# Attention sums: scan factors and product weights in PSUM, maxima in four buffers, searches between gathers

**Trace summary.** How to read it: one execution, slowest core, us unless ns; L and a number is a source line. 1 busy time by engine, 2 the same in 40 slices (tenths; PEclk the granted TensorE clock), 3 DMA queues, 4 the chain that set the end, 5 groups by cost and what they waited for, 6 DMA issues and landing times. The chain is left out here.

```text
span 16901.6 us, 153867 instructions
## 1 busy us (share of the span) xinstructions
PE 5598.7 (33%) x31198; PEld 5138.7 (30%) x31199; DVE 6588.5 (39%) x9884; ACT 4957.1 (29%) x10070; POOL 9685.1 (57%) x8608
## 2 busy tenths in 40 slices
PE   1000000000000266666630000789545445555554
PEld 0000000000000155555520000789544444355543
DVE  6802003666300466666656665430223223311212
ACT  0000001333200122222223332000266665366664
POOL 2875777888877288888840001000177776277775
PEclk9999999999999766767665555889766666665565
DMA  3345333333200244444433333558433333322224
GB/s 83 66 110 160 108 108 105 134 136 135 68 2 4 53 137 138 139 135 138 138 107 135 134 131 102 179 190 272 138 79 79 80 80 68 83 53 53 53 53 47
DMA packets 1106708, 1779.94 MB, mean 105 GB/s; under 512 B 635695, under 2 KB 762991, under 8 KB 1054229
## 3 DMA queue, kind: packets, MB, share of 16 engines
q1 hardware_dynamic: 752852, 1006.32, 18.8%
q0 software_dynamic: 281168, 503.54, 13.7%
q10 hardware_dynamic: 72432, 267.06, 4.0%
HBM read 1116.21 MB, written 658.11 MB: 105 GB/s over the span
## 5 line engine op out<-in xcount | busy, mean ns | idle before, releaser
L1373 POOL DMA_INDIRECT mean_rows<-nodes,mean_slot_index x1728 | 1634.4, 946 | 2162.9 <-DMA mean_slot_index<-top_index 1636.4
L2183 POOL DMA_INDIRECT build_rows<-gat_rows,top_src x1612 | 2226.0, 1381 | 541.5 <-issue 491.0
L807 POOL DMA_INDIRECT rec_s<-top_sorted_s,top_index x1616 | 2200.1, 1361 | 492.2 <-issue 492.2
L1373 POOL DMA_INDIRECT relate_rows<-nodes,relate_slot_index x1728 | 1633.8, 946 | 870.3 <-issue 525.6
L2252 PE MATMUL build_ps<-build_col_hot,build_row_hot 128*128 128x128 f32 x8160 | 1715.6, 389 | 1071.3 <-SPq L2159 963.0
L692 POOL DMA_INDIRECT place_rows<-gat_rows,top_src x1616 | 1715.0, 1061 | 492.7 <-issue 492.7
L2252 PEld LDWEIGHTS build_ps<-build_col_hot,build_row_hot 128*128 128x128 f32 x8160 | 1559.4, 278 | 1227.5 <-issue 1198.4
L1161 PE MATMUL carry_ps<-top_ident,top_tail 128*128 128x128 f32 x2 | 0.9, 448 | 5547.4 <-PEq L180 5547.4
L1161 PEld LDWEIGHTS carry_ps<-top_ident,top_tail 128*128 128x128 f32 x2 | 0.4, 182 | 5547.7 <-issue 5547.7
L1493 PE MATMUL mean_ps_sum<-mean_msg,mean_hot 128*128 128x192 f32 x3456 | 1079.2, 500 | 1199.0 <-ACT mean_msg L1417 1193.4
L1493 PEld LDWEIGHTS mean_ps_sum<-mean_msg,mean_hot 128*128 128x128 f32 x3456 | 1006.3, 315 | 1271.7 <-issue 1271.7
(11 more groups left out here) (399 smaller groups left out, 12052.7 us busy)
## 6 DMA issues: line engine op xcount, KB each, us to landing
spread_chunks<-blocks SPq DMA_DIRECT2D x686, 448.0 KB, 4.1
states<-attend_out SPq DMA_DIRECT2D x202, 1088.0 KB, 4.9
attend_rows<-gat_nat SPq DMA_DIRECT2D x202, 1056.0 KB, 7.2
blocks<-build_stage ACTq DMA_DIRECT2D x301, 512.0 KB
gat_nat<-place_rows ACTq DMA_DIRECT2D x202, 528.0 KB, 2.8
gat_nat<-build_rows SPq DMA_DIRECT2D x372, 198.0 KB
mean_rows<-in_edge_attr SPq DMA_DIRECT2D x864, 64.0 KB
gat_nat<-build_rows SPq DMA_DIRECT2D x124, 264.0 KB
```

What stands on the lines that cost most here:

```text
L807: nc.gpsimd.indirect_dma_start(k.rec_s.rearrange("p t r -> (p t) r"), At(k.index[:, col:col + 1], 0), k.sorted["s"][:, col, :], None).then ...
L1373: nc.gpsimd.indirect_dma_start(gathers[:, s, t, :], None, table, At(slot_index[:, s, t:t + 1], 0)).then_inc(gathered[s], 16)
L2183: nc.gpsimd.indirect_dma_start(rows[:, s, c, :], None, k.gat_rows, At(k.src[:, col:col + 1], 0)).then_inc(gathered[s], 16)
```

**Timings so far.**

| | us |
|---|---|
| median of 3 runs | 16890.73 (16884.18 to 16902.9) |
| the profiled execution's own time | 16903.37 |
| its span in the profile | 16901.6 |
| GpSimd busy | 9685.1 (57%) |
| VectorE busy | 6588.5 (39%) |
| ScalarE busy | 4957.1 (29%) |
| the scans of `attend` (L1108), both passes | 976.2 |
| the products of `attend` (L1103), both passes | 764.6 |
| the copies out of `attend` (L1044), both passes | 799.9 |

**Computes.**

```python
feat = (h @ W).reshape(n_nodes, H, Dh)
el = jnp.sum(feat * al[None], axis=-1)
er = jnp.sum(feat * ar[None], axis=-1)
e = jax.nn.leaky_relu(el[src] + er[dst], NEG_SLOPE)
m = jax.ops.segment_max(e, dst, num_segments=n_nodes)
ex = jnp.exp(e - m[dst])
s = jax.ops.segment_sum(ex, dst, num_segments=n_nodes)
a = ex / jnp.maximum(s[dst], 1e-20) * ew
out = jax.ops.segment_sum(a[:, :, None] * feat[src], dst, num_segments=n_nodes)
```

**Change tried.** The scan factors `fade` and the product weights `exw` move from SBUF to PSUM. The maxima `best` get four buffers in place of two, and the wait for the copy that frees one reaches four groups back in place of two. In `place_and_gather` the 49 searches, in one block before, are issued one by one, each ahead of a group of eight gathers of the second half.

```diff
--- before.py
+++ after.py
@@ -697,12 +697,13 @@
 
             pool.wait_ge(kept, 32)
             pool.wait_ge(ranked, 1)
-            for w in range(REAL_WIN):
-                if w >= 2:
-                    pool.wait_ge(looked, w - 1)
-                nc.gpsimd.indirect_dma_start(seen[w % 2][:], None, k.dsts, At(owner_i[:, w:w + 1], 0)
-                                             ).then_inc(sought[w % 2], 16)
             for g in range(groups // 2, groups):
+                w = g - groups // 2
+                if w < REAL_WIN:
+                    if w >= 2:
+                        pool.wait_ge(looked, w - 1)
+                    nc.gpsimd.indirect_dma_start(seen[w % 2][:], None, k.dsts, At(owner_i[:, w:w + 1], 0)
+                                                 ).then_inc(sought[w % 2], 16)
                 gather(g)
 
         @block.tensor
@@ -973,13 +974,14 @@
         raw = m.sb("raw", [P, 2, HEADS, CG])
         reset = m.sb("reset", [P, 2, HEADS, CG + 1])
         score = m.sb("score", [P, 2, HEADS, CG + 1])
-        best = m.sb("best", [P, 2, HEADS, CG + 1])
+        best = m.sb("best", [P, 4, HEADS, CG + 1])
         drop = m.sb("drop", [P, 2, HEADS, CG])
         gap = m.sb("gap", [P, 2, HEADS, CG + 1])
         under = m.sb("under", [P, 2, HEADS, CG])
-        fade = m.sb("fade", [P, R_GAT, CG + 1])
+        ps_fade = m.ps("fade", [P, 5 * 512])
+        fade = ps_fade[:, 0:R_GAT * (CG + 1)].rearrange("p (f j) -> p f j", j=CG + 1)
         work = m.sb("work", [P, 2, R_GAT, CG + 1])
-        exw = m.sb("exw", [P, 2, CG, HEADS])
+        exw = m.ps("exw", [P, 2, CG, HEADS])
         told, chain, asked, raised, faded, summed, taken, copied = (
             m.sem(x) for x in ("told", "chain", "asked", "raised", "faded", "summed", "taken", "copied"))
         loaded = [m.sem(f"loaded{s}") for s in range(3)]
@@ -1040,7 +1042,7 @@
                 act.wait_ge(summed, g + 1)
                 if g >= 2:
                     act.wait_ge(stored[b], g // 2 * 16)
-                nc.scalar.copy(out[:, b, :, R_GAT:ROW].rearrange("p j h -> p h j"), best[:, b, :, 1:CG + 1])
+                nc.scalar.copy(out[:, b, :, R_GAT:ROW].rearrange("p j h -> p h j"), best[:, g % 4, :, 1:CG + 1])
                 nc.scalar.copy(out[:, b, :, 0:R_GAT].rearrange("p j f -> p f j"), work[:, b, :, 1:CG + 1]
                                ).then_inc(copied, 1)
 
@@ -1072,20 +1074,21 @@
                                               k.keep[:, cols].unsqueeze(1).broadcast_to([P, HEADS, CG]), -1.0, BIG,
                                               ALU.add, ALU.mult))
                 if g:
-                    c.did(nc.vector.tensor_copy(score[:, b, :, 0], best[:, 1 - b, :, CG]))
+                    c.did(nc.vector.tensor_copy(score[:, b, :, 0], best[:, (g - 1) % 4, :, CG]))
                 else:
                     c.did(nc.vector.memset(score[:, b, :, 0], -BIG))
                 c.wait()
                 c.step(nc.vector.scalar_tensor_tensor(score[:, b, :, 1:CG + 1], raw[:, b], SLOPE, raw[:, b],
                                                       ALU.mult, ALU.max))
-                if g >= 2:
-                    v.wait_ge(copied, g - 1)
-                c.step(nc.vector.tensor_tensor_scan(flat(best[:, b]), flat(reset[:, b]), flat(score[:, b]), 0.0,
+                if g >= 4:
+                    v.wait_ge(copied, g - 3)
+                top = best[:, g % 4]
+                c.step(nc.vector.tensor_tensor_scan(flat(top), flat(reset[:, b]), flat(score[:, b]), 0.0,
                                                     ALU.add, ALU.max))
                 if g >= 2:
                     v.wait_ge(faded, g - 1)
-                c.did(nc.vector.tensor_sub(drop[:, b], best[:, b, :, 0:CG], best[:, b, :, 1:CG + 1]))
-                c.step(nc.vector.tensor_sub(under[:, b], score[:, b, :, 1:CG + 1], best[:, b, :, 1:CG + 1]))
+                c.did(nc.vector.tensor_sub(drop[:, b], top[:, :, 0:CG], top[:, :, 1:CG + 1]))
+                c.step(nc.vector.tensor_sub(under[:, b], score[:, b, :, 1:CG + 1], top[:, :, 1:CG + 1]))
                 nc.vector.scalar_tensor_tensor(gap[:, b, :, 1:CG + 1], drop[:, b], 0.0, reset[:, b, :, 1:CG + 1],
                                                ALU.min, ALU.add).then_inc(asked, 1)
 
@@ -1105,7 +1108,7 @@
                                             over(exw[:, b], DH)))
                 v.sem_inc(taken, 1)
                 v.wait_ge(faded, g + 1)
-                nc.vector.tensor_tensor_scan(flat(work[:, b]), flat(fade[:]), flat(work[:, b]), 0.0,
+                nc.vector.tensor_tensor_scan(flat(work[:, b]), flat(fade), flat(work[:, b]), 0.0,
                                              ALU.mult, ALU.add).then_inc(summed, 1)
 
             scores(0)
@@ -1118,7 +1121,7 @@
             v.wait_ge(summed, CGROUPS)
             b, at = (CGROUPS - 1) % 2, COLS_REAL - (CGROUPS - 1) * CG
             c.did(nc.vector.tensor_copy(k.tail[:, 0:R_GAT], work[:, b, :, at]))
-            c.step(nc.vector.tensor_copy(k.tail[:, R_GAT:ROW], best[:, b, :, at]))
+            c.step(nc.vector.tensor_copy(k.tail[:, R_GAT:ROW], best[:, (CGROUPS - 1) % 4, :, at]))
 
 
 def attention_carry(nc, k, name):
```

**Effect.** New time over old: 0.9315, so faster.

The changed kernel takes 15731.94 us (median of four runs, 15724.91 to 15737.55) against 16887.46 us before (median of four runs, one more than in the table of the time before): ratio 0.9315, 95% interval 0.9299 to 0.9331, so 6.9% faster. The profiled execution took 15737.55 us, its span is 15735.7 us, 1165.9 us less than before.

The account below looks back on a forecast made before the run. GpSimd was taken to bound placing and the first attention pass, the group cycle the second. Gains of 120 + 600 + 410 = 1130 us gave 15760 us, shaded to 15790, range 15600 to 16200.

Parts of the forecast that it names:

- The three terms of the sum: Gains forecast for the placing stage, first and second attention pass: 120 + 600 + 410 = 1130 us.
- The scatters: First attention pass: with one operand in PSUM the stall goes, 1616 scatters take about 2036 us instead of 2691; about 600 us gained.
- A rival: First pass, both tiles back in SBUF: denser, sooner finished work freed the scatters; they stay near 2050 us; no chance given.
- The second attention pass: Four maxima buffers remove the 5.7 us copy wait; late loads leave 12.3 us a cycle instead of 16.44; about 410 us gained.
- The searches: Placing stage: one search ahead of each eight gathers hides nearly all of the 125.8 us wait for VectorE's counting; about 120 us.
- The two bad cases: PSUM operands fail to release GpSimd, 16360 us; or they double scan and product, about 17070 us.
- PSUM operands don't release GpSimd: First attention pass: scatters stay held up, only 530 us go, 16360 us; no separate chance given.
- PSUM operands slow the scan and the product: Scan and product double, 8.6 us more per group; second-pass cycle 19.4 us, 300 us lost there, about 17070 us.

**Why the prediction was right.**

The forecast was 15790 us, from a sum of 15760, within 15600 to 16200; measured were 15731.94 us. The main cause of the gain is that GpSimd's scatters in the first attention pass are no longer held up by VectorE's long scan and product, now that each of these reads one operand from PSUM: 641 of the 1166 us of the span. The three terms of the sum were off by 6, 41 and 4 us, so nothing large cancelled; shading the sum to 15790 led away from the result.

- **The scatters** were forecast to gain about 600 us once the long scan and the product read one operand from PSUM. They gained 641: 2691.0 to 2050.3 us from first to last start. With both tiles put back in SBUF and all else kept, the scatters took 2714.1 us and the program 16397.69 us; with the product weights alone put back, 2338.9 and 16004.63 us. So about 289 us of it hang on the product's operand and, by difference, 375 us on the scan's. A rival, that a denser and sooner finished vector stage frees the scatters whatever the memory, falls: with both tiles in SBUF the vector work of the pass ended at 3928 us, as in the changed kernel (3931), and the scatters stayed long. The size was a little low because the forecast took some 55 us off for the short vector operations that still read two SBUF operands. The scatters measured only 14 us above the 2036 us that it gave for them without any stall, and some 10 of these 14 us belong to four scans ahead of the first group.
- The Trainium skill, "SBUF — State Buffer", section "Who interferes with whom", says that a VectorE instruction with two SBUF inputs contends with a GpSimd instruction that reads SBUF; the trace agrees, 4.73 us for a scatter under the scan with both operands in SBUF and 0.96 us with one in PSUM. The same section infers that `tensor_tensor` doesn't hold up descriptor generation; that can't be carried over to these indirect scatters, whose index column lies in SBUF: they took 3.3 to 4.3 us under a product that reads two SBUF tiles. Which part of a scatter's issue waits, no run here shows.
- **The second attention pass**, the same code without scatters, was forecast at 12.3 us a group, from VectorE's own 10.75 us and a load that leaves only behind the copy out: a gain of 410 us. It measured 1242.7 / 101 = 12.30 us and a gain of 406 us, as a cycle of 13.99 us and one of 10.74 us in turn. With two maxima buffers the pass took 1650.5 us, and with both tiles in SBUF 1242.5 us, so the buffers and not the PSUM operands bring the gain; with the load issued ahead of the store the pass took 1081.9 us, so the late load was indeed what remained.
- **The searches**, spread between the gathers to hide VectorE's counting, were forecast to give about 120 us and gave 114, read from the trace; they were not put back alone. GpSimd's wait of 125.8 us for the counts went, but 14.9 us of the searches' own issue time now show, of which 0.6 showed before; the 1616 gathers together became 3 us shorter (1715.0 to 1712.2 us).
- **The two bad cases.** "PSUM operands don't release GpSimd", 16360 us, is close to what the program takes when both tiles are in SBUF, 16397.69. "PSUM operands slow the scan and the product", 17070 us, didn't happen: the scan took 4.831 us against 4.833, the product 3.780 against 3.785. The Trainium skill, "VectorE: DVE Perf Modes", section "Why PSUM operands drop a tier", says that a PSUM operand holds an fp32 operation to the 1x mode, and the trace agrees in that these two are no slower and no faster for it.

**What to carry to other kernels.**

Where GpSimd issues indirect transfers beside VectorE, look in the timeline for transfers whose issue lasts about as long as a vector operation with two SBUF operands. Putting one operand of each in PSUM freed them here without changing the time of the two fp32 vector operations, nor of ScalarE's operation that writes the factors (2.00 us against 2.03). Where GpSimd sets the end of a stage, a shorter vector cycle there is worth nothing: with two maxima buffers the vector work of the first pass ended at 4323 us in place of 3931, and the scatters ran to 4695 us in both. The same cycle in the stage without scatters gave back 406 us. When a buffer wait is removed, compute at once which wait ends next: here it was a load queued behind a store that waits for a copy, and issuing it first gave a further 156 us.

**What the runs showed of the hardware that was not expected.**

A held scatter ends only once the vector operation has ended. In the first pass before the change each of the 101 scans and of the 101 products held one scatter, and it ended 0.76 to 0.79 us after the scan's end and 0.69 to 0.72 us after the product's; in the kernels with tiles back in SBUF these times are the same. What it costs so depends on how early in the operation it starts: with both tiles in SBUF the scatters' mean rose from 965 to 1375 ns, 16 x 0.410 = 6.6 us a group, against 8.6 us that scan and product last.

The seven short vector operations of a group that read two SBUF operands as well, 0.2 to 0.3 us each, cost the scatters next to nothing. The mean of 965 ns beside a median of 958 is 11 us over 1616 scatters, and the four opening scans, under which a scatter still takes 3.2 to 4.0 us in the changed kernel, make up nearly 10 of them.

And denser groups don't slow the loads: they land in 7.2 us where a group starts every 16.4 us, in 7.2 at 12.3 us and in 7.1 at 10.74 us.
